# Attention with squared softplus plus a LoRA FFN on eight cores: the lookahead between scores and value products goes from three groups to four

### What does this kernel compute?

```python
x = x                                     # (16, 2048, 1024) float32, H = 16, hs = 64
scores = einsum('bhqd,bhkd->bhqk', q, k) * hs ** (-0.5)
p = softplus(scores); p = p * p
p = p * causal
attn = p / (sum(p, axis=-1, keepdims=True) + 1e-09)
out = einsum('bhqk,bhkd->bhqd', attn, v)
x = layernorm(x + out @ w_proj.T + b_proj)
h = gelu(lora_linear(x, fake_quant(W_fc), ...))       # 1024 -> 4096
x = layernorm(x + lora_linear(h, fake_quant(W_proj), ...))   # 4096 -> 1024
```

### What does the change do?

The value matmuls of a job are emitted four jobs behind its scores rather than three. The normalization of a head hangs on its last value matmuls, so its instructions also stand one job later in the order of every engine. No instruction is added or removed.

```diff
@@ -491,7 +491,7 @@
                     for h in range(H):
                         for gg in range(2 * (j + 1)):
                             jobs.append((h, gg))
-                    LA = 3
+                    LA = 4
                     sq_of = {}
                     avpe_of = {}
                     pending = []
```

### What does the profiler show before the change?

How to read it: one execution, slowest core, us unless ns; L and a number is a source line. 1 busy time by engine, 2 the same in 40 slices (tenths; PEclk the granted TensorE clock), 3 DMA queues, 4 the chain that set the end, 5 groups by cost and what they waited for, 6 DMA issues and landing times. The chain is left out here.

```text
span 5342.2 us, 50668 instructions; the slowest of 8 cores (5313.1 to 5342.2 us)
## 1 busy us (share of the span) xinstructions
PE 3255.4 (61%) x12160; PEld 1138.1 (21%) x12354; DVE 1951.4 (37%) x3170; ACT 1832.1 (34%) x2257; POOL 193.7 (4%) x182
## 2 busy tenths in 40 slices
PE   0365465666775655656667610215788878888886
PEld 0121111111112211111111100102334434443443
DVE  1234444333333344443343357889211111111111
ACT  0005374775870053747658700000111111111111
POOL 0000101000000001010000000000000000000000
PEclk9976666555557766565555555555879888888987
DMA  2310101001001101010010054222000000000000
GB/s 72 94 55 26 55 12 53 8 9 35 6 7 56 55 27 55 11 53 9 7 35 7 7 164 155 71 71 71 28 32 17 17 16 32 17 17 32 17 17 17
DMA packets 91377, 205.90 MB, mean 39 GB/s; under 512 B 16823, under 2 KB 17080, under 8 KB 91100
## 3 DMA queue, kind: packets, MB, share of 16 engines
q1 hardware_dynamic: 81820, 169.09, 10.5%
q0 software_dynamic: 9280, 33.56, 1.6%
HBM read 168.79 MB, written 33.82 MB: 38 GB/s over the span
## 5 line engine op out<-in xcount | busy, mean ns | idle before, releaser
L550 DVE TENSOR_TENSOR a_p<-a_ph 128x1024 bf16<-128x1024 bf16 x640 | 446.3, 697 | 1016.8 <-ACT a_ph L547 651.9
L532 PE MATMUL psA<-a_Q,a_K 64*128 64x512 bf16 x1280 | 614.9, 580 | 302.5 <-ACT a_tE L542 298.8
L542 ACT ACTIVATE a_tE<-psA 128x1024 f32<-128x1024 f32 x640 | 655.4, 1024 | 282.1 <-PE psA L532 222.8
L969 PE MATMUL psA<-b_Wp,b_h 128*128 128x512 bf16 x1920 | 545.8, 407 | 323.3 <-DVE b_Wp L816 280.2
L547 ACT ACTIVATE a_ph<-a_tE 128x1024 bf16<-128x1024 f32 x640 | 676.1, 1056 | 92.7 <-DVE a_p L550 41.0
L580 PE MATMUL psO<-a_p,a_V 128*65 128x512 bf16 x640 | 327.4, 613 | 205.0 <-DVE a_p L563 100.0
L941 ACT ACTIVATE b_h<-psO,g_bfccol 128x256 bf16<-128x256 f32 x256 | 121.4, 474 | 949.9 <-PE psO L933 948.5
L580 PE MATMUL psU<-a_p,a_V 128*65 128x512 bf16 x640 | 305.2, 576 | 222.8 <-DVE a_p L563 133.1
L997 DVE TENSOR_SCALAR b_u<-psU 16x256 bf16<-16x256 f32 x16 | 6.6, 412 | 1105.9 <-PE psU L977 1105.9
L925 PE MATMUL psO<-b_X1T,b_Wfc 128*128 128x256 bf16 x2048 | 305.9, 299 | 72.6 <-DVE b_Wfc L816 60.0
L404 PE MATMUL psA<-a_xT,a_wqkv 128*128 128x512 bf16 x503 | 128.9, 420 | 336.3 <-DVE a_xT L291 335.6
(11 more groups left out here) (97 smaller groups left out, 2853.0 us busy)
## 6 DMA issues: line engine op xcount, KB each, us to landing
g_wstg<-xT SPq DMA_DIRECT2D x128, 256.0 KB
a_xf<-x SPq DMA_DIRECT2D x32, 512.0 KB
g_bc<-recb SPq DMA_DIRECT2D x128, 128.0 KB
x1scr<-g_xo POOLq DMA_DIRECT2D x32, 512.0 KB, 4.4
b_ws<-wfcT SPq DMA_DIRECT2D x64, 256.0 KB
b_ws<-wpF SPq DMA_DIRECT2D x64, 256.0 KB
b_x1f<-x1scr SPq DMA_DIRECT2D x32, 512.0 KB
b_ws<-wfcT SPq DMA_DIRECT2D x32, 512.0 KB
```

The lines of the kernel that those rows point to most:

```text
L532: kb.op("tensor", lambda E, r2=r2, kc=kc, pb=pb, kchunk=kchunk, pp=pp: E.matmul(psA[:, (2 * pp + r2) * 512:(2 * pp + r2 + 1) * 512], a_K[p ...
L542: ve = kb.op("scalar", lambda E, pp=pp: E.activation(a_tE[:, :], psA[:, pp * 1024:(pp + 1) * 1024], AF.Exp, scale=0.125), waits=[(sPE, sco ...
L550: vsq = kb.op("vector", lambda E, pp=pp: E.tensor_tensor(a_p2[:, pp * 1024:(pp + 1) * 1024], a_ph[:, :], a_ph[:, :], ALU.mult), waits=[(sA ...
L969: kb.op("tensor", lambda E, q=q, tc2=tc2, oh=oh, pp=pp, f=f: E.matmul(psA[:, q * 512:(q + 1) * 512], b_h[:, pp * 256 + tc2 * 128: pp * 256 ...
```

### What were the times without the change?

| | before |
|---|---|
| time, median of 2 runs | 5349.15 us (5337.57 to 5360.72) |
| the profiled execution: its time, its span | 5343.73 us, 5342.2 us |
| busy share of the span, PE / DVE / ACT / POOL | 61% / 37% / 34% / 4% |
| Exp of all jobs (L542) | 640 of 1024 ns |
| Ln of all jobs (L547) | 640 of 1056 ns |
| square of all jobs (L550) | 640 of 697 ns |
| busy from 1150 to 1400 us (250 us, mostly block 3): PE / DVE / ACT | 160.97 / 95.72 / 156.37 us, granted clock 0.57 |
| busy from 3300 us to the end (2042 us, the FFN): PE / DVE / ACT | 1446.34 / 635.48 / 296.79 us, granted clock 0.79 |

### What did the forecast say?

The prediction took ACT to set the pace in the attention. Losses of 56 + 37 + 5 = 98 us, less 10 us absorbed, gave 5437 us, 1.6% slower, with a range of 5375 to 5465.

### Did it help?

Run time went up by 1.9%.

The changed kernel took 5452.38 us (median of 11 runs, 5438.33 to 5479.51) beside 5357.46 us for the kernel before (10 runs), a ratio of 1.0187 with a 95% interval of 1.0163 to 1.0211. The forecast was 5437 us, 1.5% above this 5357.46, in a range of 5375 to 5465. The profiled execution took 5466.51 us, its span is 5465.0 us.

The account below looks back on a forecast made before the run.

Parts of the forecast that it names:

- the longer lookahead has nothing to give: Attention: ACT waited for scores only four times, one wait being 221.8 of 222.8 us, so longer lookahead on PE gains nothing.
- way to the other side: Blocks 0 and 1: scores no longer behind waiting value matmuls, chains 0.7 us shorter in 64 heads; without losses, about 5304 us.
- Block 1, forecast 56 us: Block 1: copy of the sums behind masks, plus odd heads' squares delayed by the Q chunk: 32 x 0.95 + 16 x 1.6.
- The other term: Block 1, odd heads: the square ahead of the copy needs value matmuls behind the 2.81 us Q chunk; 1.6 us each.
- Block 0, forecast 37 us: Block 0: square after the multiply waits for value matmuls it lets go, 29 us; Q chunk in the way, 8 us.
- The chunk's part on PE: Block 0: a Q chunk in the way on PE adds perhaps 0.5 us to half of the heads, 8 us.
- the two losses add up: Blocks 0 and 1: late-normalization and Q-chunk losses summed as separate terms, 32 x 0.95 + 16 x 1.6 and 29 + 8 us.
- Blocks 2 and 3, forecast 5 us and nothing: Block 2 loses a few tenths at each of 16 chunks, about 5 us; block 3, masks far from the copy, nothing.
- The 10 us taken off: Whole sum of 98 us: part absorbed, since delayed engines find their other inputs ready afterwards; 10 us less.

### Why was the prediction right?

The forecast was 1.6% slower, and the kernel became 1.87% slower (1.0163 to 1.0211), 5452.38 us beside 5357.46 us. The main cause is the place of a head's normalization. With four jobs of lookahead it stands one job later in the orders of DVE and ACT, and ACT, which sets the pace of the attention, waits longer for the copy of the sums that opens it: 421.0 us in all rather than 303.0 us. Two runs show it from both sides. With the lookahead of four kept, and the normalization alone put back to its old place, the kernel took 1.0015 of the time before (0.9995 to 1.0035). With the lookahead of three kept, and the normalization alone put one job later, it took 1.0146 (1.0106 to 1.0185). In that kernel the eight stretches of the attention grew by 68.1 us, in the changed one by 111.9 us. The other 43.8 us need the longer lookahead as well, which puts value matmuls behind the chunk of eight matmuls for the next block's Q: with these eight moved behind the value matmuls, and nothing else, the changed kernel's stretches were 42.7 us shorter.

**That the longer lookahead has nothing to give: right.** ACT waited four times for scores, both before and after. With the normalization back in place, and the chunk of Q matmuls put behind the value matmuls as well, each stretch of the attention lasted as before within 2.0 us, and all together 2091.0 beside 2089.5 us, in spite of four jobs of lookahead. The forecast's way to the other side, chains shortened by 0.7 us in 64 heads, was not seen: blocks 0 and 1 lasted 769.5 us there and 769.2 us before.

**Block 1, forecast 56 us, measured 70.6 us (35.8 and 34.8 us in the two sequences): the right mechanism, one case left out.** The forecast had 0.95 us of masks ahead of the copy for each of 32 heads, 30 us. ACT's wait rose from 1.87 to 2.93 us, 1.06 us, in 30 heads; with the normalization late but PE's order as before block 1 gained 34.3 us over both sequences. The other term was 1.6 us for each of 16 heads whose square waits for value matmuls behind the Q chunk, 26 us. The changed kernel's block 1 is 36.3 us longer than that of the kernel with the late normalization and the old lookahead, 11 us more than this term. In 14 of the 16 heads ACT waited 4.78 us in the mean beside 2.93 us in heads without a chunk, 1.8 us more, near the 1.6 us. Most of the rest is the first chunk of each block, which the forecast did not price apart. It waited 4.41 us for the cast of its own input, and the wait went on through the value matmuls to the square (8.29 us) and to ACT (9.65 us, and 8.99 us in the second sequence), over 6 us more than 2.93 us.

**Block 0, forecast 37 us, measured 47.3 us: the right mechanism, a term too small and one left out.** The forecast put 0.9 us on each of 32 heads for a square that waits for value matmuls which the multiply ahead of it lets go. The trace shows that wait, 1.36 us. But the forecast took 0.46 us as the gap of before, from one head, and the mean was 0.21 us, so that the wait grew by 1.15 us and not by 0.9. With a third buffer for the value products blocks 0 were 23.6 us shorter, so this wait was there; the third buffer took it away only in the half of the heads where no chunk was in the way, and the late normalization with the old lookahead shows it, 1.36 us, in both halves. This last kernel made blocks 0 42.3 us longer, 1.3 us a head. Left out was an order on ACT: in every second head ACT's copy of the Q chunk (0.60 us) now stands right behind the normalization, ahead of an Exp that came first before. From the Ln to the multiply these heads took 5.7 to 6.1 us with one exception before, and 6.4 us or more now; the others did not change. The chunk's part on PE was said to be 8 us, and the difference between that kernel and the changed one is 5.0 us.

**That the two losses add up: only in one order.** The forecast priced the chunk by itself. With the normalization back in place and PE's order that of the changed kernel, value matmuls stand behind the chunk as well, and blocks 0 and 1 lasted 340.8 and 427.6 us, beside 341.0 and 428.2 us before. In these blocks a square that is late costs nothing unless the copy stands behind it. The Trainium skill, "PSUM — Partial Sum Buffer", section "Engine vs sequencer instructions", says that the queues of ScalarE, VectorE and GpSimdE are strictly first in, first out. The trace agrees: ACT stood idle for 4.74 us ahead of the normalization's Ln at 747.34 us, and the Exp behind it, whose scores were done at 745.0 us, did not pass it.

**Blocks 2 and 3, forecast 5 us and nothing: wrong in sign for block 2, near for block 3.** Block 2 became 7.8 us shorter, block 3 1.8 us longer, both sequences added. The step that failed for block 2 is that a square held by the chunk holds ACT. Squares did wait for value matmuls behind the chunk, 12.2 and 11.6 us in the two sequences, but ACT's wait for the copy hardly moved (32.7 and 33.6 us, before 32.7 and 32.4 us). What fell is two other waits of ACT, both sequences added: the Ln of the jobs waited 9.6 us for squares rather than 16.0 us, and the copy of the Q chunk 27.0 us for its matmuls rather than 30.7 us. With the late normalization alone block 2 was 8.1 us shorter as well, with the four jobs of lookahead alone 10.1 us, and with the chunk behind the value matmuls, whether the normalization was late or not, as long as before within 1.4 us. Why each order shortens these waits was not tested.

**The 10 us taken off because part of the delay should be absorbed: not seen.** The blocks' terms gave 98 us before that, and the stretches show 111.9 us. The medians differ by 95 us only. The rest of the program, untouched, varied between 3244.0 and 3267.4 us in eight traces, and that covers the difference. That the forecast loss of 88 us came so near to 95 us is therefore partly luck: blocks 0 and 1 were put 25 us too low, block 2 13 us too high, and the rest of the program varies by as much. The range of 5375 to 5465 us held the time.

### What carries over to other kernels?

A lookahead constant moves more than the matmuls that it names: whatever is emitted at the end of a group moves with it, in the orders of all engines. Ask for each such instruction what will stand in front of it, and what sits behind it on the engine that sets the pace; keep short instructions that this engine waits for ahead of long ones, and give them a place of their own rather than one that follows from the lookahead. Put work with late inputs, such as the Q chunk, where no one's buffers hang behind it, and price two such moves together, since the second can cost nothing without the first.

### What did the runs show that was not expected?

The copy of the sums reads one partition, 512 numbers, and takes 0.69 us, as long as the square of 128x1024 numbers (0.69 us). So the smallest item of the normalization is a full item for those who wait.

Two of the kernels with four jobs of lookahead have the copy in its old place and differ only in the DMAs and the multiply, which stand where they stood or one job later. With the later multiply blocks 3 lasted 701.8 us rather than 712.4 us, and blocks 2 592.2 rather than 597.3 us, while blocks 0 took 14.9 us more. Waits in block 3 of the first sequence (total, times, longest), with the multiply in its old place and then one job later:

```profile
DVE a_O L625 <- DMA g_bc<-recb: 25.3, 16, 5.9
ACT a_ph L547 <- DVE a_p L550: 7.6, 18, 0.6
```

```profile
DVE a_O L621 <- DMA g_bc<-recb: 5.9, 1, 5.9
ACT a_ph L547 <- DVE a_p L550: 0.9, 3, 0.3
```

In the old place the multiply waited in every head for the DMA that brings its reciprocal, the square behind it came late, and ACT's Ln waited for the square. One job later the DMA had landed in all heads but the last. So in the long blocks a normalization gains from more work between its copy and its multiply, 10.6 us in blocks 3; moving both together, as the change does, leaves that distance as it was (26.4 us of such waits in block 3 after, 26.2 us before).
